# A smooth first count, three blocks of candidates in place of four, and a pair's flags loaded at once, in an attention layer with a top-31 mask

**Profiler page.** The page is one execution under the profiler, slowest core; times in us unless marked ns, Lnnn a source line. Parts: engine busy times, 40 slices in busy tenths (PEclk is TensorE's granted clock), DMA queues, the critical chain, the costliest instruction groups (busy, mean ns, idle before and its releaser), DMA issues.

```text
span 3362.9 us, 82622 instructions
## 1 busy us (share of the span) xinstructions
PE 2821.8 (84%) x21375; PEld 1520.3 (45%) x21375; DVE 2589.9 (77%) x12517; ACT 2415.0 (72%) x5894; POOL 2403.0 (71%) x1677
## 2 busy tenths in 40 slices
PE   5889999798989898885998999988779876887896
PEld 2344545344444444443544454544435443444454
DVE  4888788787878787777887888887778877777861
ACT  3788788686868777665786888887668865676762
POOL 1787878586778686665877788876668865676782
PEclk7799999898999899897999999998889988888987
DMA  2101011110201111011010111111011110110000
GB/s 81 43 19 45 25 37 24 38 31 17 47 19 40 27 31 36 20 33 23 21 45 24 34 26 46 27 35 34 18 33 27 39 31 17 33 27 24 23 14 7
DMA packets 91166, 102.82 MB, mean 31 GB/s; under 512 B 34513, under 2 KB 52946, under 8 KB 90578
## 3 DMA queue, kind: packets, MB, share of 16 engines
q1 hardware_dynamic: 88544, 93.73, 11.6%
q10 hardware_dynamic: 2034, 2.76, 0.2%
HBM read 20.86 MB, written 8.39 MB: 9 GB/s over the span
## 4 chain that ended last, share of the span: by engine, by line
PE 43%; DVE 20%; issue 15%; ACT 11%; DVEq 4%; POOL 4%; SPq 1%; ACTq 0%; DMA 0%; POOLq 0%
DVE cand L874 7%; PE Y_ps L614 5%; PE bench L684 5%; PE ST_ps L628 5%; PE ctxT_ps L642 4%; PE ST_ps L625 4%; PE bench L678 4%; ACT junk L467 4%; PE Y_ps L611 3%; PE bench L555 3%; PE Y_ps L612 3%; DVEq L956 3%; POOL mask L1105 3%; ACT above L476 3%; DVE S L867 3%
## 5 line engine op out<-in xcount | busy, mean ns | idle before, releaser
L1105 POOL TENSOR_SCALAR mask<-S,thr,mb 128x512 bf16<-128x512 f32 x1024 | 2115.0, 2078 | 43.3 <-POOL mb L1099 24.8
L874 DVE MAX8 cand<-Y_ps 128x8 f32<-128x128 f32 x4096 | 1081.3, 286 | 5.1 <-issue 5.1
L467 ACT ACTIVATE junk<-S,nt 128x512 bf16<-128x512 f32 x1024 | 733.5, 716 | 479.6 <-DVE S L867 476.1
L867 DVE TENSOR_SCALAR_CACHE_REDUCE S<-S_ps,na 128x512 f32<-128x512 f32 x1024 | 759.2, 742 | 274.0 <-PE S_ps L601 222.6
L476 ACT ACTIVATE above<-S,s,steep 128x512 bf16<-128x512 f32 x1024 | 822.3, 803 | 0.0
L611 PE MATMUL Y_ps<-ones_b,nbig 128*128 128x512 bf16 x1024 | 410.6, 401 | 380.6 <-DVE cand L874 359.9
L484 ACT ACTIVATE PT<-ST_ps 128x512 f32<-128x512 f32 x1024 | 595.7, 582 | 180.9 <-PE ST_ps L628 179.5
L1097 POOL TENSOR_SCALAR rbig<-rmax 128x8 f32<-128x8 f32 x128 | 31.0, 242 | 745.6 <-DVEq L961 745.5
L625 PE MATMUL ST_ps<-QS,KS 64*128 64x512 f32 x1024 | 463.2, 452 | 94.1 <-ACT PT L484 90.4
L601 PE MATMUL S_ps<-KS,QS 64*128 64x512 f32 x1024 | 531.6, 519 | 4.2 <-DVE S L867 2.8
L614 PE MATMUL Y_ps<-KS,QS 64*128 64x512 f32 x1024 | 531.2, 519 | 0.0
(11 more groups left out here) (124 smaller groups left out, 3809.5 us busy)
## 6 DMA issues: line engine op xcount, KB each, us to landing
QS<-Qhi SPq DMA_DIRECT2D x512, 32.0 KB, 2.0
KS<-Khi SPq DMA_DIRECT2D x512, 32.0 KB, 2.0
KS<-Klo SPq DMA_DIRECT2D x512, 32.0 KB, 2.0
QS<-Qlo SPq DMA_DIRECT2D x512, 32.0 KB, 2.0
xTs<-in_xT SPq DMA_DIRECT2D x17, 512.0 KB, 3.7
xs<-in_x SPq DMA_DIRECT2D x16, 512.0 KB, 4.0
out<-xs SPq DMA_DIRECT2D x16, 512.0 KB, 2.9
hT<-in_wgT ACTq DMA_DIRECT2D x1, 768.0 KB
```

Of the source, the lines that this page charges most:

```text
L467: nc.scalar.activation(junk[:, :], S[:, score_place(j)[0], :], ACT.Sign, bias=nt0[:, hb, col:col + 1], scale=-1.0, accum_out=s0[:, j % 8:j ...
L867: nc.vector.tensor_scalar(S[:, at, :], S_ps[n % 2][:, :], na[:, hb, col:col + 1], None, ALU.add, op1=ALU.max, accum_out=rmax[:, n % RING:n ...
L874: mx = nc.vector.max(cand[:, j % CANDS, i, :], Y_ps[j % 2][:, i * BW:(i + 1) * BW])
L1105: nc.gpsimd.tensor_scalar(mask[:, h % MASKS, t, :], S[:, score_place(j)[0], :], thr[:, r:r + 1], mb[:, r:r + 1], ALU.is_lt, op1=ALU.add).t ...
```

**Old kernel.**

| what | value |
|---|---|
| median time (3 runs) | 3371.53 us (3361.68 to 3378.98) |
| the profiled execution: its own time | 3364.7 us |
| its span | 3362.9 us |
| PE busy | 2821.8 us (84%) |
| DVE busy | 2589.9 us (77%) |
| ACT busy | 2415.0 us (72%) |
| POOL busy | 2403.0 us (71%) |
| mean granted TensorE clock | 0.915 of full speed |
| granted clock, 2000 to 2100 us; 1509 to 1525 us | 1.00; 0.72 |
| PE busy, 2000 to 2100 us; 1509 to 1525 us | 91.34 us of 100; 5.44 us of 16 |
| chain that ended last, by engine | PE 43%, DVE 20%, issue 15%, ACT 11%, DVEq 4%, POOL 4% |
| chain, line 874 (block maxima); line 956 (flag loads) | 7%; 3% |

**Reference program.**

```python
U = min(L, int(FACTOR * math.log(L)))                 # 31
scores = jnp.einsum('bhqd,bhkd->bhqk', Q, K) / math.sqrt(D)
top_vals, _ = jax.lax.top_k(scores, U)
scores = jnp.where(scores < top_vals[..., -1:], -jnp.inf, scores)
context = jnp.einsum('bhqk,bhkd->bhqd', jax.nn.softmax(scores, axis=-1), V)
# then x @ Wo.T + bo, residual and layer norm, a gated FFN, residual and layer norm
```

**Patch.** The first count sums tanh of 8 times the distance from the first guess, in deviations, where it summed signs; the constants of both guesses follow it. A tile's 512 columns are cut into blocks of 171, 171 and 170 where there were four of 128, so that the sort sees 24 candidates and not 32. A flagged pair's eight flags are loaded by one call where each had a load of its own, and the loads have no bounds to assert.

```diff
-Z = 1.7
-EXPECTED = 22.82
-Z2 = 1.689
-SHRINK = 0.62
+Z = 1.68
+STEEP = 8.0
+EXPECTED = 24.34
+Z2 = 1.668
+SHRINK = 0.78
 BETA = SHRINK / (L * float(np.exp(-Z * Z / 2) / np.sqrt(2 * np.pi)))
 ZERO = Z2 + BETA * (L / 2 - EXPECTED)
-BLOCKS = 4
-BW = L // BLOCKS
+BLOCKS = 3
+EDGES = (0, 171, 342, L)
@@ count_first
-nc.scalar.activation(junk[:, :], S[:, score_place(j)[0], :], ACT.Sign, bias=nt0[:, hb, col:col + 1], scale=-1.0,
+nc.scalar.activation(junk[:, :], S[:, score_place(j)[0], :], ACT.Tanh, bias=at_zero[:, :],
+                     scale=slope[:, hb, col:col + 1],
                      accum_out=s0[:, j % 8:j % 8 + 1]).then_inc(cnt0_done, 1)
@@ top_of_block
-mx = nc.vector.max(cand[:, j % CANDS, i, :], Y_ps[j % 2][:, i * BW:(i + 1) * BW])
+mx = nc.vector.max(cand[:, j % CANDS, i, :], Y_ps[j % 2][:, EDGES[i]:EDGES[i + 1]])
@@ check
-some = dve.value_load(flag_i[0:1, c, PAIR:PAIR + 1], min_val=0, max_val=PAIR * P)
+some = dve.value_load(flag_i[0:1, c, PAIR:PAIR + 1])
 with dve.If(some > 0):
+    _, flagged = nc.values_load_multi_w_load_instructions(flag_i[0:1, c, 0:PAIR], engines=(mybir.EngineType.DVE,))
     for t in range(PAIR):
-        flagged = dve.value_load(flag_i[0:1, c, t:t + 1], min_val=0, max_val=P)
-        with dve.If(flagged > 0):
+        with dve.If(flagged[t] > 0):
             general((g * PAIR + t) % TILES)
@@ vector, once
+nc.vector.memset(at_zero[:, :], -STEEP * (ZERO - Z))
@@ first_thresholds
-nc.gpsimd.tensor_scalar(nt0[:, hb, :], sd2[:, :], -(ZERO - Z) / 2, None, ALU.mult).then_inc(stat_step, 1)
+nc.gpsimd.tensor_scalar(slope[:, hb, :], rsd2[:, :], -2.0 * STEEP, None, ALU.mult).then_inc(stat_step, 1)
```

More of the change, by code:

```diff
@@ L219, in build @@
         asd = sb("asd", [P, NT * HALF])
-        nt0 = sb("nt0", [P, 2, NT * HALF])
+        slope = sb("slope", [P, 2, NT * HALF])
+        at_zero = sb("at_zero", [P, 1])
         na = sb("na", [P, 2, NT * HALF])
```

**Forecast.** TensorE was taken to pace the kernel between flagged pairs, VectorE close behind and working alone at flagged ones. 3371 - 80 - 10 - 40 + 15 = 3256 us; a little recovered clock makes 3245, range 3130 to 3340.

**Outcome.** The edit saved 5.9% of the run time.

The changed kernel took 3170.36 us (3168.07 to 3172.31), the kernel before in the same comparison 3369.41 us: a ratio of 0.9406, 95% interval 0.9383 to 0.9430, or 199 us less. The prediction was 3245 us, with a range of 3130 to 3340.

A forecast was written before the change was run, and what follows sets the result against it.

The forecast's parts named there:

- the bottleneck: Whole kernel: TensorE paces it between flagged pairs, VectorE close behind; at a flagged pair VectorE works alone while TensorE stands still.
- One load for eight flags: Flag tests at flagged pairs: about 3.4 us less from each, about 80 us over 23 pairs, nearly all on the path.
- 10 for the bounds: Register work of the 128 first loads, 0.18 us each: at most 23 us less, counted as 10.
- I expect these to cancel: Flagged pairs: smooth count narrows the second count's spread, three blocks overflow more easily; 15 to 30 pairs, about 9 us each.
- The candidates: VectorE's block maxima: three for four save 0.15 us a tile, 150 us of VectorE, about a quarter on the path; counted 40.
- The slower first count: ScalarE's first count: per-row scale takes 803 instead of 716 ns, 89 us of a mostly waiting ScalarE; counted 15 us back.
- The other side: Flagged pairs: three blocks hide a candidate twice as often, 60 pairs at 9 us, about 3590 us; chance of slower 0.08.

**Why the prediction was right on the whole, and which steps missed.**

The direction and the bottleneck were right. The kernel took 199 us less, where 126 were forecast. The main cause is VectorE's stalls at flagged pairs (pairs of heads in which some row's threshold isn't sure, so that VectorE searches exactly), in which TensorE stands still: with the search left out the kernel before took 3074 us in place of 3365, and the changed one 3037 in place of 3170, so that these stalls cost 291 us before and 134 after. That is 157 us of the gain: 23 flagged pairs became 16, and one costs 8.4 us where it cost 12.6. The other 38 us are gained between the searches: the cheaper check of pairs with no flag brought 47 us alone, and the other two edits together cost some 9. (The two parts sum to 195 and not to 199, since the kernel before took 3365 us in one comparison and 3369 in the other.)

- **One load for eight flags, forecast at 80 us and 10 for the bounds.** The mechanism was right, the size was off. The loads alone brought 132 us. A stall fell from 12.8 to 8.1 us, 4.7 and not 3.4. From one flag's test to the next it took 0.81 us with a load each and takes 0.19 us without: besides 0.30 us of load and 0.18 of register work there were an assertion and pauses between the instructions. Eight times 0.62 us, less the 0.60 of the one load, are 4.4 of the 4.7 us. And I left out that the code behind the condition costs time also where it is jumped over: with no search in either, the kernel with the new loads took 3028 us against 3074, 47 us less, of which up to 26 can be the bounds of the first loads that went with the same edit. VectorE's unexplained idle times above 1 us number 35 with the long body, 33 of them right behind a check, and 2 with the short one. The Trainium skill, in "Runtime: NRT & Kernel Launch", section "Instruction fetch mechanics", says that instructions are fetched ahead in sequence and that a taken branch to a target outside the fetched window must wait for a fetch. The idle times agree with that: up to 3.35 us, at fixed places of the loop, mostly with an 8 KB transfer of the instruction queue in them, and gone behind the checks with a shorter jump.
- **"I expect these to cancel", of the number of flagged pairs.** This is the step that failed: that the smooth count and the three blocks change the number of flagged pairs by equal and opposite amounts. With the loads in place and the smooth count added to four blocks, 3 pairs were flagged in place of 23; with three blocks in place of four, 16. The two pull in opposite directions, as forecast, and are far from equal. At 8.9 us a pair (205 us for 23 with the loads alone) the first is worth about 178 us, and at 8.4 the second costs about 109.
- **The candidates, forecast at 40 us.** The maxima took what was forecast (3 x 327 ns for 4 x 286). In the changed kernel the three blocks are worth about 48 us off the stalls, worked out from the run with four blocks, near the forecast. They cost more than that in flagged pairs: the changed kernel with four blocks took 3109 us against 3170. **Three blocks in place of four made the kernel slower by 61 us** (54 by the ratios to the kernel before, as the two were measured in different comparisons). Three blocks with the old count and the old loads showed no gain (3088 against 3074 us, no search in either), and there the cost of jumps had moved too and TensorE's granted clock was lower (0.948 against 0.960), so that it settles nothing.
- **The slower first count, forecast at 15 us on a ScalarE that is "mostly waiting".** The duration was right (808 ns from 716), the price was not: about 56 us with four blocks, worked out. The share of ScalarE's idle time misled; with the stalls left out of the kernel before, VectorE was busy 80% of the span, ScalarE 79% and GpSimd 78%, close behind TensorE's 90%, and 0.09 us more a tile had little slack to go into. Five sequences without a search took 907 us with the fast count and four blocks, 924 with the slow count and four, and 905 with the slow count and three. So three blocks took the price back between the searches. What the slow count costs beside three blocks was not run.
- **The other side**, three blocks that hide a candidate more often and so flag 60 pairs, came in its mechanism and not in its number: with the smooth count three blocks flagged 16 pairs where four flagged 3. The total stayed below 23 since the smooth count had more to give than they took. How many pairs three blocks flag with the sign count was not run.

In total: loads 132 us less, smooth count 123 less (3233 to 3109), three blocks 61 more. That the time fell within the range was in part luck: the forecast had the smooth count at 15 us more and the three blocks at 40 less, so that it was off by some 138 us one way and 101 the other, and these errors offset each other.

**What to carry to other kernels.**

Where a rare slow path stands in an engine's stream, price it by a run in which its condition is never true: 23 visits in 128 cost 9% of this kernel, each about as much as VectorE's whole gap. An edit that makes work smaller and a fallback more frequent has to be priced in visits, and each edit of a bundle by itself: here one of three gave back about a quarter of what the other two had gained (61 of 255 us). Values that the sequencer needs for a branch belong in one load, and the code behind a rarely taken condition should be short, because in this kernel it was paid for when it was jumped over, too.

**What the runs showed of the hardware that was not expected.**

- One load of eight values from SBUF into registers took 602 ns, a load of one 303 ns, so that, divided evenly, a further value costs about 43 ns.
- A compare and branch on VectorE's sequencer took 43 to 76 ns, and with the flags loaded at once 0.19 us pass from the start of one such branch to that of the next. The Trainium skill, in "Advanced Engine Details and Errata", section "Control Flow Timing", gives about 108 ns for a compare and branch; where the two differ, the measurement decides. The rows of the kernel before, at the check and at the flags:

```profile
L954 DVEq COMPARE_BRANCH  x128: 50/72/76, 80.8 to 3269.4; - x128
L957 DVEq COMPARE_BRANCH  x208: 43/56/72, 121.9 to 3115.4; - x104
```

- Behind jumps over code that never ran VectorE stood idle up to 3.35 us, and with three maxima a tile in place of four in the surrounding loop the idle time in front of the sort was 144.8 us in place of 95.5.
- ScalarE's activation with a scale by row took 803 to 808 ns for 512 columns whether the function was sign or tanh, and 716 ns with a constant scale (the bias was by row each time). The Trainium skill, in "ScalarE: Activation LUTs", section "What ACT_TABLE_LOAD costs", says that each operand given by row adds about 93 ns, whatever the function; the 87 to 92 ns here agree.
